# Routing logits split from the gate products in the first stage of a two-layer kernel, with the squarings, copies and loads around them rearranged

### What does this kernel compute?

```python
x = L0_attn_x
xn = _layernorm(x, axis=-1)
x = x + recurrence(xn) + experts(xn)
xn = _layernorm(x, axis=-1)
x = x + _L1_attn_ref(xn, ...) + _L1_ffn_ref(xn, ...)

# recurrence(x)
gate = jax.nn.sigmoid(jnp.einsum('bld,ed->ble', x, Wg) + bg)
xg = x * gate
s = jnp.einsum('bdn,dnm->bdm', s, A) + xt[..., None] * Bp     # every step of the sequence
y = jnp.einsum('bdn,dn->bd', s, Cp) + Dp * xt                 # then y + xg, normalised

# experts(x)
logits = x_flat @ router_w
gate_vals, gate_idx = jax.lax.top_k(logits, TOP_K)
h = jax.nn.gelu(jnp.einsum('nd,edf->enf', x_flat, w1) + b1[:, None, :], approximate=False)
out = jnp.einsum('enf,efd->end', h, w2) + b2[:, None, :]      # x + out normalised, summed by gates
```

### What was edited?

- The router's product is done alone (8 columns a tile, all in one PSUM bank) for all 8 groups, straight after the transposes. The gate products (128 columns) follow much later, one group behind each step of squaring level 3.
- Squaring level 1 no longer runs between the groups; it starts when the logits are done. Levels 1 to 3 use two pairs of PSUM banks instead of three, and some steps of levels 1 and 4 wait for one more copy.
- ScalarE, not VectorE, copies the transposed rows out of PSUM, between its copies for level 0 and level 1. They go to an array of all tiles.
- VectorE normalises all rows in one go into the array that the scatter reads; the copy by GpSimd into it is gone. It reads the logits from PSUM, and adds the gate bias after the routing.
- The loads of x go first on SyncE's queue; the loads of A, its transpose, Cp and Bp go to ScalarE's queue. VectorE builds its half of the block-diagonal matrices after the statistics of the first two quarters of x.

```diff
+        xnT_all = y_all
...
         def sq_banks(lv, q):
-            pair = 2 if lv == 1 else (len(SQ_STEPS) * lv + q) % 3
+            n = len(SQ_STEPS) * lv + q
+            pair = 2 * (n % 2) if 1 <= lv <= 3 else n % 3
...
         @block.sync
-            for k, src in enumerate((A, At)):
-                sp.dma_start(A_rows[:, k, :, :], src.rearrange("(g i) n m -> (i n) g m", i=CH8)).then_inc(s_a_in, 16)
-            sp.dma_start(bc_sb[:, 0, :], CpT).then_inc(s_bc_in, 16)
-            sp.dma_start(bc_sb[:, 1, :], BpT).then_inc(s_bc_in, 16)
             for k in range(4):
                 sp.dma_start(x_all[:, 8 * k:8 * k + 8, :], x_t[:, 8 * k:8 * k + 8, :]).then_inc(s_x_in[k], 16)
...
         @block.gpsimd
-            with pool.Fori(0, GROUPS // 2) as h:
-                for b in range(2):
-                    g = 2 * h + b
-                    pool.wait_ge(s_xn_ready, GT * g + GT)
-                    pool.sem_inc(s_pool_pace, 1)
-                    pool.tensor_copy(xn_all[:, bass.ds(GT * g, GT), :], xn[:, b, :, :]).then_inc(s_xn_saved, 1)
             pool.wait_ge(s_slots_zeroed, 16)
-            pool.wait_ge(s_xn_saved, GROUPS)
+            pool.wait_ge(s_xn_ready, TILES)
...
         @block.tensor (in square)
                 if n >= 3:
-                    pe.wait_ge(s_m_copied, n if lv == 1 else n - 2)
+                    pe.wait_ge(s_m_copied, n if q < 3 and lv in (1, 4) else n - 1 if 1 <= lv <= 3 else n - 2)
...
+            def turned(g):
+                if g > 1:
+                    pe.wait_ge(s_xnT_ready, g - 1)
                 for q in range(GT):
                     pe.wait_ge(s_xn_ready, GT * g + q + 1)
+                    last = nc.tensor.transpose(bank[6 + g % 2][:, P * q:P * q + P], xn_all[:, GT * g + q, :], ident[:, :])
                 last.then_inc(s_tr_done, 1)
...
+            def scored(g):
+                pe.wait_ge(s_xnT_ready, g + 1)
+                for t in range(GT * g, GT * g + GT):
+                    last = mm(bank[3][:, E * t:E * t + E], xnT_all[:, t, :], wg_sb[:, D:D + E], start=True, stop=True)
+                last.then_inc(s_logits_done, 1)
...
+            def gates(g):
+                if g:
+                    pe.wait_ge(s_pre_ready, max(g - 1, 1))
+                else:
+                    pe.wait_ge(s_pos_ready, 1)
                 for q in range(GT):
-                    last = mm(bank[2 * b + q // 2][:, (D + E) * (q % 2):(D + E) * (q % 2 + 1)], xnT[:, b, P * q:P * q + P], wg_sb[:, :],
-                              start=True, stop=True)
+                    last = mm(bank[2 + g % 2][:, P * q:P * q + P], xnT_all[:, GT * g + q, :], wg_sb[:, 0:D], start=True, stop=True)
                 last.then_inc(s_gate_done, 1)
...
-            turned(0, 0)
-            turned(1, 1)
-            gates(0, 0)
-            for g in range(1, GROUPS - 1):
-                turned(g + 1, (g + 1) % 2)
-                gates(g, g % 2)
-                square(1, g - 1)
-            gates(GROUPS - 1, 1)
-            pe.wait_ge(s_pre_ready, GROUPS + ONE)
+            turned(0)
+            for g in range(1, GROUPS):
+                turned(g)
+                scored(g - 1)
+            scored(GROUPS - 1)
...
             for q in range(len(SQ_STEPS)):
-                square(2, q)
+                square(1, q)
                 if q == 3:
                     count()
-            level(3)
+            level(2)
+            for g in range(GROUPS):
+                if g < len(SQ_STEPS):
+                    square(3, g)
+                gates(g)
+            pe.wait_ge(s_pre_ready, GROUPS)
             for lv in range(4, LEVELS):
                 level(lv)
...
         @block.scalar
+            for k, src in enumerate((A, At)):
+                act.dma_start(A_rows[:, k, :, :], src.rearrange("(g i) n m -> (i n) g m", i=CH8)).then_inc(s_a_in, 16)
+            act.dma_start(bc_sb[:, 0, :], CpT).then_inc(s_bc_in, 16)
+            act.dma_start(bc_sb[:, 1, :], BpT).then_inc(s_bc_in, 16)
...
-            for lv in range(LEVELS):
+            level(0)
+            for g in range(GROUPS):
+                act.wait_ge(s_tr_done, g + 1)
+                copy(xnT_all[:, GT * g:GT * g + GT, :].rearrange("p q d -> p (q d)"), bank[6 + g % 2][:, :]).then_inc(s_xnT_ready, 1)
+            for lv in range(1, LEVELS):
                 level(lv)
...
         @block.vector
             for k in range(4):
                 dve.wait_ge(s_x_in[k], 16)
                 for q in range(8 * k, 8 * k + 8):
                     last = v.bn_stats(stats[:, q, :], x_all[:, q, :])
+                if k == 1:
+                    dve.wait_ge(s_mask8_ready, 1)
+                    dve.wait_ge(s_a_in, 32)
+                    v.tensor_tensor(M[:, :, 0:P].rearrange("p g (d m) -> p g d m", m=N),
...
+            for t in range(TILES):
+                v.tensor_scalar(xn_all[:, t, :], x_all[:, t, :], mv[:, t, 0:1], rstd[:, t:t + 1], ALU.subtract, ALU.mult).then_inc(s_xn_ready, 1)
...
-            dve.wait_ge(s_pre_ready, GROUPS + ONE)
-            best(logits[:, :, :], m1, hot1[:, :, :])
+            dve.wait_ge(s_logits_done, GROUPS)
+            logits = bank[3][:, 0:TILES * E].rearrange("p (t e) -> p t e", e=E)
+            best(logits, m1, hot1[:, :, :])
...
             v.tensor_copy(eid[:, :], eidf[:, :]).then_inc(s_eid_ready, 1)
 
+            for g in range(GROUPS):
+                dve.wait_ge(s_gate_done, g + 1)
+                v.tensor_tensor(xg_all[:, GT * g:GT * g + GT, :], bank[2 + g % 2][:, :].rearrange("p (q d) -> p q d", q=GT),
+                                bg_bc[:, :].rearrange("p (a d) -> p a d", a=1).broadcast_to([P, GT, D]), ALU.add).then_inc(s_pre_ready, 1)
```

More of the change, by code:

```diff
@@ L125, in two_layer_kernel @@
         xnT = sb("xnT", [P, 2, GW])
-        logits = sb("logits", [P, TILES, E])
         hot1 = sb("hot1", [P, TILES, E])
@@ L209, in two_layer_kernel @@
         s_xn_ready = sem("xn_ready")
-        s_xn_saved = sem("xn_saved")
+        s_logits_done = sem("logits_done")
         s_tr_done = sem("tr_done")
@@ L389, in _ @@
             chain = Count(pool, s_pool_chain)
-            for started in (s_pre_ready, s_rev_ready, s_out_ready, s_attn_ready,
+            for started in (s_rev_ready, s_out_ready, s_attn_ready,
                             *s_out_stored, *s_st_out):
@@ L578, in _ @@
             level(0)
-            def turned(g, b):
+            def turned(g):
+                if g > 1:
+                    pe.wait_ge(s_xnT_ready, g - 1)
                 for q in range(GT):
                     pe.wait_ge(s_xn_ready, GT * g + q + 1)
-                    last = nc.tensor.transpose(bank[6 + b][:, P * q:P * q + P], xn[:, b, q, :], ident[:, :])
+                    last = nc.tensor.transpose(bank[6 + g % 2][:, P * q:P * q + P], xn_all[:, GT * g + q, :], ident[:, :])
                 last.then_inc(s_tr_done, 1)
-            def gates(g, b):
+            def scored(g):
                 pe.wait_ge(s_xnT_ready, g + 1)
-                if not isinstance(g, int) or g:
-                    pe.wait_ge(s_pre_ready, g - 1 + ONE)
+                for t in range(GT * g, GT * g + GT):
[6 more added lines that the diff above has]
+                    pe.wait_ge(s_pos_ready, 1)
                 for q in range(GT):
-                    last = mm(bank[2 * b + q // 2][:, (D + E) * (q % 2):(D + E) * (q % 2 + 1)], xnT[:, b, P * q:P * q + P], wg_sb[:, :],
-                              start=True, stop=True)
+                    last = mm(bank[2 + g % 2][:, P * q:P * q + P], xnT_all[:, GT * g + q, :], wg_sb[:, 0:D], start=True, stop=True)
                 last.then_inc(s_gate_done, 1)
@@ L598, in _ @@
             pe.wait_ge(s_m_copied, len(SQ_STEPS))
-            turned(0, 0)
-            turned(1, 1)
-            gates(0, 0)
-            for g in range(1, GROUPS - 1):
-                turned(g + 1, (g + 1) % 2)
-                gates(g, g % 2)
-                square(1, g - 1)
-            gates(GROUPS - 1, 1)
-            pe.wait_ge(s_pre_ready, GROUPS + ONE)
+            turned(0)
[3 more added lines that the diff above has]
+            scored(GROUPS - 1)
             def count():
                 pe.wait_ge(s_mask_ready, 1)
+                pe.wait_ge(s_xnT_ready, GROUPS)
                 mflat = mask[:, :, :].rearrange("p t e -> p (t e)")
@@ L879, in _ @@
             for k in range(GROUPS // 2):
-                act.wait_ge(s_pre_ready, 2 * k + 2 + ONE)
+                act.wait_ge(s_pre_ready, 2 * k + 2)
                 xs = xg_all[:, 2 * GT * k:2 * GT * k + 2 * GT, :]
@@ L1032, in layer_norm @@
                 inverse_root(root, mean_var[:, 0:n, 1], eps)
[L1035 to L1040, removed]
             for k in range(4):
@@ L1045, in _ @@
                     last = v.bn_stats(stats[:, q, :], x_all[:, q, :])
+                if k == 1:
+                    dve.wait_ge(s_mask8_ready, 1)
+                    dve.wait_ge(s_a_in, 32)
```

(13 more changed lines are left out.)

### What did one profiled run look like?

One profiled execution on the slowest core, in us unless ns is written; L12 is line 12 of the kernel. 1 busy time (PEld: TensorE's weight loads), 2 busy tenths in 40 slices (PEclk: granted clock), 3 DMA queues, 4 the chain that ended last, 5 costly groups with the idle time before them and its releaser, 6 DMA issues.

```text
span 594.7 us, 13553 instructions
## 1 busy us (share of the span) xinstructions
PE 505.0 (85%) x3828; PEld 390.9 (66%) x3829; DVE 412.3 (69%) x1350; ACT 272.0 (46%) x601; POOL 264.4 (44%) x313
## 2 busy tenths in 40 slices
PE   1899986565999999999955075899999999999996
PEld 2899983344899999999933032566565656566655
DVE  5988104200368888888863881989899999997573
ACT  0326753322666666666611082155353535354520
POOL 6110777775055555555555778562623030400000
PEclk9999987888999999999997589699999999999999
DMA  8998116994712222222251111110100000000000
GB/s 179 266 312 222 54 49 183 366 321 134 247 38 71 71 71 71 71 71 71 62 176 47 49 52 42 37 42 14 41 13 18 0 18 0 18 0 18 1 19 19
DMA packets 75281, 52.76 MB, mean 89 GB/s; under 512 B 10481, under 2 KB 71793, under 8 KB 75249
## 3 DMA queue, kind: packets, MB, share of 16 engines
q1 hardware_dynamic: 69088, 41.86, 24.2%
q0 software_dynamic: 4096, 8.40, 4.8%
q10 hardware_dynamic: 2064, 2.10, 1.1%
HBM read 35.37 MB, written 16.97 MB: 88 GB/s over the span
## 4 chain that ended last, share of the span: by engine, by line
PE 46%; DVE 19%; POOL 17%; issue 10%; DMA 6%; DVEq 1%; SPq 1%; POOLq 0%; ACT 0%; ACTq 0%
POOL slots_in L463 10%; PE bank L701 9%; PE bank L690 9%; PE bank L760 8%; POOL w_sb L512 5%; PE bank L747 5%; DMA xt<-slots_in 3%; DVE toep L1298 2%; DVE big L1333 2%; DVE stats L1020 2%; DVE mid L1298 2%; DVE x_all L1270 2%; DMA w_sb<-slots_out,pos 1%; PE bank L592 1%; PE bank L830 1%
## 5 line engine op out<-in xcount | busy, mean ns | idle before, releaser
L463 POOL DMA_INDIRECT slots_in<-xn_all,pos x64 | 63.4, 990 | 38.5 <-DVE pos L1162 19.4
L701 PEld LDWEIGHTS bank<-w_sb,mid 128*128 128x128 f32 x640 | 77.6, 192 | 2.0
L690 PE MATMUL bank<-xT,mid 128*128 128x256 f32 x320 | 77.7, 387 | 1.3 <-ACT mid L919 1.3
L701 PE MATMUL bank<-w_sb,mid 128*128 x640 | 77.7, 275 | 0.0
L512 POOL DMA_INDIRECT w_sb<-slots_out,pos x64 | 62.0, 969 | 23.7 <-issue 17.4
L928 ACT ACTIVATE mid<-bank,b_sb 128x256 f32<-128x256 f32 x160 | 62.9, 475 | 10.2 <-issue 8.5
L690 PEld LDWEIGHTS bank<-xT,mid 128*128 128x128 f32 x320 | 59.0, 195 | 8.2 <-issue 1.7
L484 POOL TENSOR_TENSOR mid<-mid,etab 128x256 f32<-128x256 f32 x40 | 31.6, 789 | 61.7 <-DVE mid L1243 58.3
L570 PE MATMUL bank<-big 128*128 128x128 f32 (+5 forms) x224 | 45.9, 288 | 12.9 <-POOL big L413 11.9
L1298 DVE TENSOR_TENSOR mid<-bank,causal 128x512 f32<-128x512 f32 x64 | 39.7, 682 | 9.0 <-PE bank L747 8.1
L571 PE MATMUL bank<-big 128*128 128x128 f32 (+2 forms) x224 | 44.7, 282 | 0.0
(11 more groups left out here) (208 smaller groups left out, 1081.8 us busy)
## 6 DMA issues: line engine op xcount, KB each, us to landing
big<-impulse_responses SPq DMA_DIRECT2D x4, 2048.0 KB, 11.2
toep<-impulse_responses SPq DMA_DIRECT2D x3, 2048.0 KB, 12.1
slots_in<-zero_sb SPq DMA_DIRECT2D x1, 5120.0 KB, 22.7
xt<-slots_in SPq DMA_DIRECT2D x40, 128.0 KB, 2.2
slots_out<-mid SPq DMA_DIRECT2D x40, 128.0 KB, 2.0
w_sb<-in_w SPq DMA_DIRECT2D x8, 512.0 KB, 8.7
x_all<-in_x SPq DMA_DIRECT2D x4, 512.0 KB, 6.8
toep<-impulse_responses ACTq DMA_DIRECT2D x1, 2048.0 KB, 8.6
```

Of the source, the lines that this page charges most:

```text
L463: pool.indirect_dma_start(out=slots_in.ap(), out_offset=bass.IndirectOffsetOnAxis(ap=pos[:, k, t:t + 1], axis=0), in_=xn_all[:, t, :], in_ ...
L690: last = mm(bank[2 * p + c // 2][:, MW * (c % 2):MW * (c % 2) + MW], w1s[:, p, P * c:P * c + P], xT[:, p, :], start=True, stop=True)
L701: last = mm(bank[4 + p][:, P * q:P * q + P], hT[:, p, c, P * q:P * q + P], w2_sb[:, bass.ds(e, 1), c, :].rearrange("p a d -> p (a d)"), st ...
```

### How fast was the old version?

| | before |
|---|---|
| median of 3 runs | 596.16 us |
| profiled execution, own time | 596.4 us |
| its span | 594.7 us |
| mean granted TensorE clock over the span | 0.945 of full speed |
| PE busy | 505.0 us (85%) |
| DVE busy | 412.3 us (69%) |
| ACT busy | 272.0 us (46%) |
| POOL busy | 264.4 us (44%) |
| POOL's share of the chain that ended last | 17% |

### What was predicted before the run?

Scatter and squarings-to-convolution meet at the experts' start; the latter, 5.1 us shorter, gains about 10 us. Experts start near 147 instead of 144.2: 3 - 2 (stalls gone) = +1 us, so 597.0 us, 8 times in 10 between 592.0 and 601.0.

### What happened to the run time?

Slower: a run takes 3.9% more time than it did.

The changed kernel takes 619.84 us, the median of 4 runs (615.98 to 624.05), against 596.36 us for the kernel before (4 runs): a ratio of 1.0394, 95% interval 1.0314 to 1.0473. The profiled execution took 622.25 us, its span is 620.6 us, and its mean granted TensorE clock 0.92 instead of 0.945.

What follows compares the result with a forecast made beforehand.

Steps and rivals of the forecast that it cites:

- the squarings' path, not the scatter's, would set the experts' start: Before the experts: squarings to convolution, 5.1 us shorter than the scatter's path, is loaded and ends near 148 us.
- this path would grow by about 10 us: Squarings to convolution: 5.5 us of logit products, about 4.5 us of copy waits, later start and edges; about 10 us together.
- level 0 would end 1 us later: Squaring level 0, at the kernel's start: may end 1 us later, with x and A loading together.
- TensorE would go on at full clock: TensorE ahead of the experts: no step of the prediction said this; its terms took full-clock durations.
- nothing would be added between the squarings and the convolution: Squarings' end to first convolution: the prediction had no term for added time here.
- the serial steps, squarings that wait for ScalarE's copies of the step before, would cost 4.5 us: Squaring levels 1 and 4: two steps each wait for the previous step's copies, 1.1 us each, about 4.5 us.
- the separate logit products would add 5.5 us: TensorE, squarings' path: logit products done apart from the gate products add 5.5 us of work.
- the scatter would end 7 us earlier, near 135: Scatter's path: eight groups take about 10 us instead of 20.2, so the scatter ends some 7 us earlier, near 135.
- less overlap with the scatter would give back about 2 us in the convolution: Convolution: fewer microseconds of overlap with the scatter give back about 2 us.
- the experts would save about 2 us by starting without stalls: Experts' start: no stalls behind the last Toeplitz loads and no idle TensorE ahead, worth about 2 us together.

### Why was the prediction wrong?

The prediction was 597.0 us, between 592.0 and 601.0; the kernel takes 619.84. It had the right path, with the right slack, and mis-sized what the change lays on it.

The main cause of the outcome: the change loads TensorE's way through squarings, impulse response and convolution, which had only 5.1 us of slack, with 24.7 us by the end of the squarings (106.6 us instead of 81.9) and 5.5 us more up to the first convolution. The 24.7 are, by stretch: 6.4 from late matrices, 5.2 from half clock during the logits and level 1, about 5 from serial steps (2.1 in level 1 at full clock, 3.0 in level 4), 8.3 from the gate products in level 3; these sum to 24.9, and level 2 gave a little back. With the loads put back, the serial waits gone and the logit products 128 columns wide, the kernel takes 603.14 us: 16.6 of the 23.5 us that the medians differ by.

- That the squarings' path, not the scatter's, would set the experts' start: right. In the changed kernel the scattered rows are there at 163.0 us, and TensorE comes to them at 170.5. A run of the kernel before with its fourth level of squaring held up, so that the impulse response came 9.0 us later, lost only 1.9 us (597.83 us): the slack of some 5 us is real.
- That this path would grow by about 10 us: the step that failed, by its terms below; it grew by 30.2. The sum was also a little short in itself: 5.5, 4.5 and 1 us make 11, and from 139.1 that is 150 and not 148.
- That level 0 would end 1 us later: mis-sized; by the first transposes it was 6.4 us. The matrices A and its transpose, 128 KB each, were given a queue beside that of x. The transpose of A took 11.5 us from issue to landing instead of 4.2, and both halves of the block-diagonal matrices waited for it. The Trainium skill, "DMA: Bandwidth & Descriptors", section "Issuing engines are not separate DMA queues", says that transfers started by different engines run on the same 16 DMA engines and interleave; the trace agrees, with these two numbers. With only the order of the loads put back the kernel took 613.14 us.
- That TensorE would go on at full clock: this was not said as a step, but every term of the sum took full-clock durations, and it failed. The granted clock fell to 0.50, the 1.2 GHz level, during the 8-column products and stayed there through most of level 1: 16.5 us instead of 11.2 with wide products. With the logit products 128 columns wide, and only the weights' columns reordered for it, the clock stayed at 1.00 and the kernel took 611.49 us. The Trainium skill, "TensorE: Matmul & The Clock Gate", Part 1, says that the gate is set by how busy TensorE has been; by the profile TensorE was busy 6.00 of 6.00 us in the slice in which the clock fell, so in this case that busy time does not foretell it.
- That nothing would be added between the squarings and the convolution: it had no term, and the stretch took 30.4 us instead of 24.9, at a granted clock of 0.61 instead of 0.79. Why the clock stayed low for longer there is open.
- That the serial steps, squarings that wait for ScalarE's copies of the step before, would cost 4.5 us: right in size, about 5 us at full clock. In level 1 the program asks for no more copies than before: the kernel before waits there for all of them too, but a group's transposes and products stood between two steps. In level 4 the first three steps wait for the copies of two more steps than before, not of one. With the waits shortened the kernel took 612.10 us; that is more than the waits alone give back, as level 1 also left the half clock sooner.
- That the separate logit products would add 5.5 us: mis-sized. A group of transposes and logits took 1.28 us, where transposes and all products had taken 1.37, and the gate products then came as a pass of their own, which made level 3 8.3 us longer.
- That the scatter would end 7 us earlier, near 135: failed. Routing did begin 2.2 us earlier, but the count stood behind four steps of level 1, mostly at half clock (VectorE waited 8.3 us), and the scatter started 4.9 us later than before. In this kernel that was not what held the experts up. With the three edits named above it started 7.1 us earlier than before, and TensorE was still at the convolution when the rows had come.
- That less overlap with the scatter would give back about 2 us in the convolution: failed. From the first convolution to the last the changed kernel took as long as before (first at 106.9, end near 139 before; 137.0 and 169.7 after); the convolution waited for its 2 MB Toeplitz loads in both.
- That the experts would save about 2 us by starting without stalls: failed. From the first turned rows to the end of the profiled execution it was 450.1 us instead of 450.5.

### What carries over to other kernels?

When work is moved off the path that sets the end, price the path that comes next to the microsecond, clock and all: here it was 5.1 us away, and 30.2 us fell on it. Splitting a product by its columns did not split its cost here: with the transposes, a group took 1.28 us at 8 columns and 1.37 at 136, with the same 64 weight loads in both, 0.19 us each by the profile (the transposed rows are the weights), so the columns split off came as a whole second pass. And look at what runs beside a load that starts the longest chain: a second queue did not shield it from a large transfer, and it took 11.5 us to land instead of 4.2.

### What did the runs show of the hardware that was not expected?

- Narrow products took the clock down with TensorE busy all the time: in the changed kernel it fell from 1.00 to 0.50 during 64 instructions of 8 columns among 32 transposes, and with 128 columns in the same order and number it stayed at 1.00.
- The clock also fell during or just behind the 4-column products that begin the impulse response (32 instructions, 5.46 us in the changed kernel and 3.73 before), in the kernel before as well, and how long it stayed down differed: the stretch from the end of the squarings to the first convolution took 24.9 us before, 30.4 in the changed kernel, and 25.1 with wide logit products. What decides it was not found; it may be much of the spread between runs of the changed kernel (616 to 624 us), which is argued and not shown.
- GpSimd's product of 128x2048 elements took 5.77 us, in the kernel before and in the changed one, where VectorE began its own product of that size (2.29 us) at the same time, and 3.66 us with the loads put back, where VectorE's began 6.9 us later.
